# The last group's output projection: where Wo's rows are split, and in which order it is multiplied

**Profile.** One profiled execution on the slowest core, in us unless ns is written; L12 is line 12 of the kernel. 1 busy time (PEld: TensorE's weight loads), 2 busy tenths in 40 slices (PEclk: granted clock), 3 DMA queues, 4 the chain that ended last, 5 costly groups with the idle time before them and its releaser, 6 DMA issues.

```text
span 2079.5 us, 30169 instructions
## 1 busy us (share of the span) xinstructions
PE 2012.5 (97%) x9800; PEld 1684.3 (81%) x9800; DVE 1247.9 (60%) x1898; ACT 917.7 (44%) x2218; POOL 609.0 (29%) x473
## 2 busy tenths in 40 slices
PE   7999999999999899999999999999999999999999
PEld 5888788888888778888888887877888888888877
DVE  6786676776778665445444456575544544444555
ACT  4782585486368343333333344443333333333334
POOL 2230231132133634445443211022444544300000
PEclk9999999999999999999999999999999999999999
DMA  4216214322523222122222566564212222246666
GB/s 174 88 57 224 97 57 173 119 77 103 176 77 144 92 92 81 71 91 91 73 78 103 181 226 214 189 231 157 81 71 91 91 71 80 102 154 210 206 233 220
DMA packets 95210, 267.45 MB, mean 129 GB/s; under 512 B 14208, under 2 KB 41856, under 8 KB 89728
## 3 DMA queue, kind: packets, MB, share of 16 engines
q1 hardware_dynamic: 95104, 266.13, 37.3%
HBM read 221.25 MB, written 39.32 MB: 125 GB/s over the span
## 4 chain that ended last, share of the span: by engine, by line
PE 86%; SPq 4%; DVE 4%; issue 2%; ACT 2%; DMA 1%; POOL 0%; DVEq 0%; ACTq 0%; POOLq 0%
PE ps L1454 27%; PE ps L1456 27%; PE ps L1455 27%; SPq L372 3%; PE ps L1504 2%; SPq L369 1%; PE ps L1495 1%; PE ps L1496 1%; ACT pb L763 1%; DMA x<-in_x 1%; PE ps L1549 1%; DVE xo L1356 1%; PE ps L1655 1%; DVE dl L1029 1%; PE ps L1666 1%
## 5 line engine op out<-in xcount | busy, mean ns | idle before, releaser
L1454 PE MATMUL ps<-xop_h,w_h 128*128 128x512 f32 x1208 | 473.1, 392 | 2.3 <-issue 2.3
L1456 PE MATMUL ps<-xop_h,w_l 128*128 128x512 f32 x1208 | 471.0, 390 | 0.0
L1455 PE MATMUL ps<-xop_l,w_h 128*128 128x512 f32 x1208 | 470.9, 390 | 0.0
L1454 PE MATMUL ps<-dh,hh 128*128 128x512 f32 x672 | 265.3, 395 | 6.4 <-DVE xo L1356 5.1
L1454 PEld LDWEIGHTS ps<-xop_h,w_h 128*128 128x128 f32 x1208 | 227.5, 188 | 49.2 <-issue 2.7
L1456 PEld LDWEIGHTS ps<-xop_h,w_l 128*128 128x128 f32 x1208 | 227.3, 188 | 47.5
L1455 PEld LDWEIGHTS ps<-xop_l,w_h 128*128 128x128 f32 x1208 | 227.6, 188 | 46.4
L1456 PE MATMUL ps<-dh,hl 128*128 128x512 f32 x672 | 261.9, 390 | 0.0
L1455 PE MATMUL ps<-dl,hh 128*128 128x512 f32 x672 | 261.9, 390 | 0.0
L1029 DVE TENSOR_TENSOR w_l<-fraw,w_h 128x512 fp32r<-128x512 f32 x130 | 129.6, 997 | 213.9 <-ACT w_h L706 213.9
L706 ACT ACTIVATE w_h<-fs 128x512 fp32r<-128x512 f32 x168 | 105.6, 632 | 284.9 <-PE ps L1456 280.4
(11 more groups left out here) (159 smaller groups left out, 3852.8 us busy)
## 6 DMA issues: line engine op xcount, KB each, us to landing
dr<-in_wd SPq DMA_DIRECT2D x132, 512.0 KB, 4.1
fraw<-in_wf SPq DMA_DIRECT2D x42, 1024.0 KB, 5.2
wc_raw<-in_wc SPq DMA_DIRECT2D x44, 512.0 KB, 4.6
hd<-hb SPq DMA_DIRECT2D x42, 512.0 KB, 2.9
hr<-hd SPq DMA_DIRECT2D x84, 192.0 KB, 3.1
wr_raw<-in_wr SPq DMA_DIRECT2D x24, 512.0 KB, 3.5
x<-in_x SPq DMA_DIRECT2D x5, 2048.0 KB, 8.6
x1d<-x SPq DMA_DIRECT2D x16, 512.0 KB, 4.1
```

The lines of the kernel that those rows point to most:

```text
L1454: pe.matmul(out, w_hi_, m_h, start=first, stop=False, skip_group_check=goes_on)
L1455: pe.matmul(out, w_hi_, m_l, start=False, stop=False, skip_group_check=goes_on)
L1456: return pe.matmul(out, w_lo_, m_h, start=False, stop=last, skip_group_check=goes_on)
```

**Starting point.**

| what | value |
|---|---|
| time, median of 3 runs | 2081.16 us (2079.67 to 2088.84) |
| profiled execution | 2081.12 us, span 2079.5 us |
| TensorE (PE) busy | 2012.5 us, 97% |
| VectorE (DVE) busy | 1247.9 us, 60% |
| ScalarE (ACT) busy | 917.7 us, 44% |
| GpSimd (POOL) busy | 609.0 us, 29% |
| chain that ended last | PE 86%, DMA-issuing queue 4%, DVE 4% |

**Reference program.**

```python
x = x + tanh(g_xattn) * attention(layernorm(x), ctx, ctx, Wq, Wk, Wv, Wo)   # 32 heads, 8 of keys and values
h = layernorm(x)
x = x + tanh(g_ffn) * ((silu(h @ W_gate.T) * (h @ W_up.T)) @ W_down.T)      # 2752 hidden features
```

**Change tried.** Three parts. Row 7 of Wo gets a place of its own (`wl_raw`, where the keys lay that are no longer read) and is loaded together with rows 5 and 6, in every group. In the last group alone, the fourth pair of normalisations on VectorE moves behind the splits of rows 4 to 7, and TensorE takes these rows as the outermost loop for the first sequence, both halves of each. Around the start of the feed-forward part some token steps go ahead of weight splits, on ScalarE and VectorE, the factor of the fifth product is split earlier, and the last sequence's residual sum and its statistics become two functions with token steps between them.

```diff
+        wl_raw = at("wl_raw", [P, D], F32, o_kc)
...
-                for i in (5, 6):
-                    sp.dma_start(wo_raw[:, i - 5, :], wr[i]).then_inc(wo_in[i - 5], 16)
+                for i in (5, 6, 7):
+                    sp.dma_start(wl_raw[:, :] if i == 7 else wo_raw[:, i - 5, :], wr[i]).then_inc(wo_in[i - 5], 16)
...
-                load_wr(g, 7)
...
+                elif s == 0 and j == 4:
+                    act.wait_ge(xp_done, 8)
+                    act.wait_ge(ts_ready, 16)
                 elif s == 0:
                     act.wait_ge(xp_done, 12)
                     act.wait_ge(ts_ready, 16)
...
# ScalarE, first_quad
-                weight_hi(0, 0, 0, 4)
+                first_tokens_hi(range(12, 14))
                 weight_hi(0, 0, 0, 5)
-                first_tokens_hi(range(12, 16))
+                first_tokens_hi(range(14, 16))
                 weight_hi(0, 0, 0, 6)
                 first_tokens_hi(range(16, 20))
                 act.wait_ge(x1_out, 16 * (BATCH - 1) + 1)
-                first_tokens_hi(range(20, 24))
+                first_tokens_hi(range(20, 28))
                 act.wait_ge(p_done, 4)
                 nc.scalar.activation(hb[:, 0, :], ps[:, 0, :], ACT.Silu).then_inc(silu, 1)
-                first_tokens_hi(range(24, 28))
...
# ScalarE, between the last group and first_quad
             first_tokens_hi(range(4, 6))
+            first_tokens_hi(range(6, 8))
             weight_hi(0, 0, 0, 3)
-            first_tokens_hi(range(6, 8))
+            weight_hi(0, 0, 0, 4)
...
             def add_attention(g, t, n):
+                add_output(g, t, n)
+                stats2(g, t, n)
+
+            def add_output(g, t, n):
                 dve.wait_ge(o_done, g * NB + (n + 1))
...
+            def stats2(g, t, n):
                 dve.wait_ge(x1_add, g * YN + (2 * n + 2))
...
+            def normalise_first(t):
+                for h, where in enumerate((xa[:, t, :], xb[:, t, :])):
+                    b = 4 * h + t
+                    nc.vector.tensor_scalar(where, where, mv2[:, b, 0:1], rstd2[:, b:b + 1],
+                                            ALU.subtract, ALU.mult).then_inc(xs_ready, 1)
...
-                    for t in range(NB):
...
+                    for t in range(NB - 1):
+                        normalise_first(t)
                 for e in range(4):
                     split_wr(g, 4 + e)
+                if last:
+                    normalise_first(NB - 1)
...
# VectorE, first_quad
-                first_tokens_lo(range(8, 12))
-                add_attention(NG - 1, LAST_ORDER[3], 3)
-                weight_lo(0, 0, 0, 4)
+                first_tokens_lo(range(8, 14))
+                add_output(NG - 1, LAST_ORDER[3], 3)
                 weight_lo(0, 0, 0, 5)
-                first_tokens_lo(range(12, 16))
+                first_tokens_lo(range(14, 15))
+                stats2(NG - 1, LAST_ORDER[3], 3)
+                first_tokens_lo(range(15, 16))
                 make_u2(0, 0, 0)
...
# VectorE, between the last group and first_quad
             add_attention(NG - 1, LAST_ORDER[1], 1)
+            first_tokens_lo(range(4, 6))
             for j in range(3):
                 weight_lo(0, 0, 0, j)
-            first_tokens_lo(range(4, 6))
+            first_tokens_lo(range(6, 8))
             weight_lo(0, 0, 0, 3)
-            first_tokens_lo(range(6, 8))
             add_attention(NG - 1, LAST_ORDER[2], 2)
+            weight_lo(0, 0, 0, 4)
...
# TensorE, last group
                 if last:
+                    for e in range(4, NO):
+                        pe.wait_ge(wr_lo, g * NO + (e + 1))
+                        for d in range(NH):
+                            ins = o_part(e, LAST_ORDER[0], d)
+                    ins.then_inc(o_done, 1)
                     for n, t in enumerate(LAST_ORDER):
-                        for d in range(NH):
+                        for d in range(NH if n else 0):
                             for e in range(4, NO):
-                                if n == d == 0:
-                                    pe.wait_ge(wr_lo, g * NO + (e + 1))
                                 ins = o_part(e, t, d)
```

More of the change, by code:

```diff
@@ L203, in gated_cross_attention_ffn @@
         wr_in = sem("wr_in")
-        wo_in = [sem("wo_in0"), sem("wo_in1")]
+        wo_in = [sem("wo_in0"), sem("wo_in1"), sem("wo_in2")]
         kv_in = [[sem(f"kv_in{i}_{h}") for h in range(2)] for i in range(NKV)]
@@ L341, in load_wr @@
                 if i > 0:
-                    sp.wait_ge(wr_lo, g * NO + (i if i != 7 else 5))
+                    sp.wait_ge(wr_lo, g * NO + i)
                 sp.dma_start(wr_raw[:, :], wr[i]).then_inc(wr_in, 16)
@@ L713, in split_wr @@
             def split_wr(g, i):
-                if i in (5, 6):
+                if i >= 5:
                     act.wait_ge(wo_in[i - 5], g * 16 + 16)
-                    copy(wr_h[:, i % RS, :], wo_raw[:, i - 5, :]).then_inc(wr_hi, 1)
+                    copy(wr_h[:, i % RS, :], wl_raw[:, :] if i == 7 else wo_raw[:, i - 5, :]).then_inc(wr_hi, 1)
                 else:
-                    act.wait_ge(wr_in, g * (16 * (NO - 2)) + 16 * (i + 1 if i < 5 else i - 1))
+                    act.wait_ge(wr_in, g * (16 * (NO - 3)) + 16 * (i + 1))
                     copy(wr_h[:, i % RS, :], wr_raw[:, :]).then_inc(wr_hi, 1)
@@ L1037, in split_wr @@
                 dve.wait_ge(wr_hi, g * NO + (i + 1))
-                raw = wo_raw[:, i - 5, :] if i in (5, 6) else wr_raw[:, :]
+                raw = wr_raw[:, :] if i < 5 else wl_raw[:, :] if i == 7 else wo_raw[:, i - 5, :]
                 minus(wr_l[:, i % RS, :], raw, wr_h[:, i % RS, :]).then_inc(wr_lo, 1)
```

**Outcome.** Change in run time: -0.42%.

The kernel after takes 2074.8 us, median of 7 runs (2073.1 to 2077.4), beside 2081.7 us before in the same measurement (2079.7 to 2088.8). The ratio is 0.9958, 95% interval 0.9943 to 0.9973, so 8.7 us less by the ratio, with an interval of 5.6 to 11.9 us; the two medians differ by 6.9 us. The profiled executions have spans of 2079.5 us before and 2071.3 us after.

What follows compares the result with a forecast made beforehand. TensorE, busy 97% of the span, was taken to bound the kernel. Terms 3.8 + 1.7 + 1.0 + 1.9 = 8.4 us, from 2081.2 to 2073 us; range 2068 to 2079.

Steps and rivals of the forecast that it cites:

- The waits for Wo's rows: End of the last attention group: three TensorE waits for low parts of Wo's rows, 3.8 us, all should go.
- 1.7 us of clock: Behind the waits for Wo's rows: granted clock of 0.92, worth 0.08 x 21 = 1.7 us, should go too.
- the tokens ahead of the weight splits: Before the fourth pair of transposes: tokens ahead of weights should remove a 1.0 us wait, part of 5.3 us.
- all 3.8 us go: Last group: late normalisation and rows outermost should remove all three waits for the rows' low parts, 3.8 us.
- Slow splits beside GpSimd: Last group: low parts of rows 5 and 6 take 2.26 us each beside GpSimd's differences, against 1.2 us earlier.
- Six matmuls to a row instead of three: Last group, rows outermost: each row gives TensorE six matmuls, about 1.4 us, and not three.
- row 7 brings nothing in the first three groups: First three groups: the trace shows no TensorE wait for Wo's rows, so loading row 7 early brings nothing there.
- The wait behind the last residual sum: Behind the last residual sum, statistics and two weight splits: 3.46 us becomes about 1.3, 1.3 and 0.9; some 1.9 back.
- 5.2 - 3.5: Last residual sum: 3.46 us wait plus 1.7 us clock loss make 5.2; expected waits of 1.3, 1.3 and 0.9 remain.
- The way to a slower end: Third product: ScalarE, awaiting GpSimd's last difference (about 2 us later), holds up tokens: 4 us over gains, about 2085 us.

**Why the prediction was right, and in which steps it was not.**

**The outcome.** Forecast were 8.4 us less and 2073 us, within 0.5%; measured were 2074.8 us and 8.7 us less by the ratio (0.9958, interval 0.9943 to 0.9973), 6.9 us less by the medians. The main cause: at the end of the last group's output projection and in the first feed-forward products TensorE stands still for 4.9 us and not 9.1, and it no longer drops to its lower clock, which it did twice in the kernel before, for about 1.6 us each. That is 7.4 us. From ScalarE's split of Wo's row 4 to the last sum of the first quad it takes 63.80 us, not 72.07, and these 8.27 us are the whole difference of the two profiled spans (8.2 us); the last 0.9 us of them is not accounted for by these rows.

**The sum: near in part by luck.** Up to the first feed-forward product it took 6.86 us less, where 6.5 were forecast; from there to token step 12 it took 0.22 us more, where nothing was; from token step 12 to 18 it took 2.42 us less, where 1.9 were; and from token step 20 to the last sum 0.80 us more, where nothing was. Two gains came out larger than forecast and two small losses had been left out, and these nearly cancel.

**The waits for Wo's rows: right in sum, wrong in cause.** The forecast gave 3.8 us of waits and 1.7 us of clock to the rows' splits and their order, and 1.0 us to the tokens ahead of the weight splits: 6.5 us up to the first product. From the split of row 4 to the first product it took 6.86 us less (37.06 to 30.20). But the parts do not add up so. With only the changes to Wo's rows in place (load, late normalisation, TensorE's order) this stretch got 2.46 us shorter, with only the new order of tokens and weight splits 1.40 us, with both 6.86 us. The step that failed is the one that let "all 3.8 us go" by itself. When TensorE gets its rows earlier and GpSimd its inputs later, VectorE's three weight splits come while GpSimd still makes its differences. Two of them then take 3.4 us, where they took 1.3 us (1.28 with the token order alone). In the old order the token steps stand behind them, and with only the changes to the rows TensorE waits 3.37 us there and loses its clock again. With the whole change but these three splits ahead of the tokens of steps 4 and 5, it waits 4.55 us and the stretch takes 35.67 us, so 5.5 us of the 6.86 hang on this one line of order. In the kernel after, the two splits still take 3.48 us, but behind the tokens, where nobody waits.

**Slow splits beside GpSimd: right.** The forecast read from 2.26 us to a split, against 1.2 us elsewhere, that GpSimd's differences slow VectorE. After, rows 5 and 6 take 2.37 us together. With the fourth normalisation put back ahead of them they take 4.54 us, and the whole stretch takes 2.4 us more. The Trainium skill, "SBUF — State Buffer", section "Who interferes with whom", says that a VectorE instruction with two SBUF inputs contends with a GpSimd instruction that reads SBUF. The traces agree: the row splits, with both inputs in SBUF, took 2.27 us beside GpSimd and 1.2 us without, while the splits of tokens, with one input in PSUM, took 1.27 to 1.29 us for two in either case.

**Six matmuls to a row instead of three: a small part.** With the rest of the change in place, the old order of halves costs 1.2 us and the late load of row 7 1.9 us, by one trace each. The forecast that row 7 brings nothing in the first three groups held: all of the gain lies behind them, and with row 7 loaded late TensorE waits for no row of Wo ahead of 690 us. It overlooked that the load of x stands behind row 7 in the queue: with row 7 late, VectorE waited 1.94 us for x.

**The wait behind the last residual sum: right in kind, 0.5 us too small.** Forecast were three waits of 1.3, 1.3 and 0.9 us in place of one of 3.46, and 1.9 us back. They were 0.98, 0.99 and 0.44 us, the clock stayed at 1.00, and from token step 12 to step 18 it took 9.80 us (731.92 to 741.72), not 12.22 (738.29 to 750.51): 2.4 us back. The forecast's own terms give 5.2 - 3.5 = 1.7 us and not 1.9; in sum the three waits came out 1.1 us smaller than forecast.

**The SiLU: put at nothing in the forecast, without a reason.** ScalarE's SiLU, with a table load of 1.28 us ahead of it, moved behind the last token steps. VectorE's weight split waits for ScalarE behind it and stands ahead of a combination, and TensorE waits 1.70 us for that one. Moved back, it gives 0.8 us (15.24 us, not 16.06, from token step 20 to the last sum). The Trainium skill, "ScalarE: Activation LUTs", section "What ACT_TABLE_LOAD costs", has about 1283 ns for the load itself, and the trace agrees; it adds a drain of about 1380 ns, of which this trace shows nothing, since the copy ahead of the load ends at 753.19 us, the load starts at 753.21 us and the SiLU 1.29 us later.

**The way to a slower end did not happen, by little.** GpSimd's last difference did end late, at 727.51 us: 3.5 us later than before, where the forecast had about 2. Its last eight differences, beside VectorE's splits, took 11.97 us and not 10.09. ScalarE stood still 6.13 us until it was done, at 727.59 us. The first token of that stage then got its high part at 728.13 us, and the stretch from the first product to token step 12 took 5.43 us, not 5.21: 0.2 us, where the forecast named 4 us more than the gains.

**What to carry to other kernels.**

When a wait on a nearly full engine is removed, look at what the engines behind it do in the time that now comes earlier: here a two-input split on VectorE slid under GpSimd's work, and 4.4 of the 6.86 us won up to the first feed-forward product hung on the order of a few instructions that looked worth 1.0 us. Put the work that the bound engine waits for ahead of work that another engine can slow down. Parts of one change that are worth a few us each are told apart by marks in the trace, since the medians scatter by more.

**What the runs showed of the hardware that was not expected.**

- A wait costs more than its row says. The idle time is counted from a matmul's modelled end, 0.39 us after its start, while the starts of matmuls of 512 columns follow each other by 0.227 us; and the first matmul behind a wait is followed after 0.34 us. So each costs about 0.16 + 0.11 = 0.27 us more: a row of 1.26 us is 1.53 us. With the normalisation ahead, a wait of 0.57 us is 0.84 us, which is what a split of 2.2 us leaves open over six matmuls of 1.37 us.
- The slowing goes both ways. Where VectorE's two-input splits ran beside them, four of GpSimd's differences took 5.50 and 6.47 us in the kernel after, and 5.03 and 5.06 us in the kernel before, where they hardly met.
- The granted clock fell behind three waits of 1.26 us with three matmuls between them (to 0.68 of full speed on average over 705 to 710 us), behind one of 3.46 us before, behind one of 3.37 and one of 3.45 us with only Wo's rows changed, and behind one of 4.55 us with three weight splits put back ahead of the tokens. It did not fall behind three of 0.57 us (with the fourth normalisation ahead again), nor in the kernel after behind three of 0.98, 0.99 and 0.44 us or one of 1.70 us. At the lower level, 1.2 GHz, matmuls of 512 columns start every 0.43 us, at 2.4 GHz every 0.227 us. The two falls before cost about 1.6 us each: behind the first, nine starts took 3.74 us, where 0.34 us and eight times 0.227 us are 2.16. The one behind 3.45 us cost more, about 2.7 us: three token steps with their matmuls took 6.17 us, and 3.44 us at the full clock.
